# A four-layer graph network: message sweeps written out, with the node work cut into chunks inside them

## The chip, the cores and the metric

The kernel runs on one core of one Trainium2 chip. The metric is the time of one execution on the device in microseconds (us), as a median of runs; lower is better. Five engines work beside one another and meet through semaphores: PE multiplies matrices, DVE (VectorE) and ACT (ScalarE) work on elements, POOL (GpSimd) here issues the gathers by index, and SP issues the other loads and stores. The words group, tile, sweep and chunk are used as defined in the section on the kernel.

## What is computed

There are 12,500 nodes with 32 features each and 200,000 edges, sorted by their destination. `edge_attr_32` holds 32 features of each edge. Four layers follow one another, each on a normalised copy of `x`; every layer gathers the features of the source node of each edge and adds something made from them into the destination node.

```python
h = jnp.maximum(_layernorm(x), 0.0)
x = x + relu(concat([h, segment_sum(h[src], dst) / maximum(cnt, 1)]) @ W + b)      # layer 0
h = jnp.maximum(_layernorm(x), 0.0)
out = hid = relu(h @ lin0_w.T + lin0_b)                                            # layer 1
w_e = (relu(edge_attr @ en1_w.T + en1_b) @ en2_w.T + en2_b).reshape(-1, 32, 32)
for _ in range(6):
    msg = einsum('ei,eio->eo', out[src], w_e)
    m = relu(segment_sum(msg, dst) + conv_bias)
    out = hid = gru_cell(m, hid)
x = x + out
h = jnp.maximum(_layernorm(x), 0.0)                                                # layer 2
x = x + (1 + eps) * h + segment_sum(relu(h[src] + edge_attr), dst)
h = jnp.maximum(_layernorm(x), 0.0)                                                # layer 3
deg = segment_sum(where(src != dst, 1, 0), dst) + 1
x = x + (segment_sum(w * dis[src] * h[src], dst) + dis * h) * dis                  # dis = 1/sqrt(deg)
```

Every pass over all edges is a sweep: one for layer 0 (kind 0), six for layer 1 (kind 1), one each for layers 2 and 3 (kinds 2 and 3), nine in all.

## The kernel before

**Tiling.** 128 edges make a tile, 10 tiles a group. There are 1563 tiles, so 157 groups, the last with 3 tiles. A first stage (lines 175 to 342) loads the inputs, ranks the edges inside each tile, finds the first node of each group (`base`) and decides with `dense` whether the destinations lie close enough together for the dense form; with these inputs they do. All else here is the dense form. The other form, for scattered destinations, stands behind a branch that isn't taken.

**A sweep** is `dense_phase(kind)` (line 830), called by `message_sums` (line 1171). In step s each engine does its share of group s. SP loads the group's table of source indices `idxb` (line 870) and its edge data. POOL does one small addition (`pool_tick`, line 912) that carries its waits, then 10 indirect DMAs (line 915): each gathers 128 rows of 32 features from the table `feat` in DRAM into `xg`, which has four buffers. So POOL may start group g when PE is done with the sums of group g - 4 (`e_s1`). In kind 1, DVE spreads each tile (`xm`, line 946), PE multiplies it with the edges' hidden values (line 1013), ACT takes the product out of one of four PSUM banks (line 1134), and PE combines a group with 64 small products (line 1030), folds it and chains it to the group before (lines 1040 to 1050). In kinds 0, 2 and 3 a 0/1 matrix `member` (line 968) times the gathered rows (line 1071) gives the sums; ahead of it kind 2 adds the edge features and cuts at zero (lines 975, 979), and kind 3 multiplies by the weights (line 983), all with both operands in SBUF. ACT stores each group's window of 128 node sums to `nodesum` in DRAM (line 1115), one after the other. `sweep` (line 842) writes out the first eight groups; the groups from 8 on are a loop over four groups at a time.

**Between sweeps** all engines meet. POOL clears some 40 semaphores (`close`, line 112), SP loads the whole of `nodesum` into `agg` (line 1165), the engines meet again, and a node phase works on all 12,500 nodes, held as 125 partitions by 100 nodes. After kind 1 it is the GRU cell (lines 1372 to 1438): 25 rounds of two transposes, two copies by ACT and four products (`products`, line 1208), with gates on DVE and ACT in five chunks; each chunk's new features go to `feat` (line 1419). After kind 0 there are two node blocks, after the last kind 1 the GRU and a norm (line 1446), after kind 2 one norm block, and at the end a store of the output (line 1494). Then the engines meet, and the next sweep's index load and gathers begin. The gathers of a sweep read `feat` at random, so the whole of it has to be written first.

```python
with eng.Fori(2, G // 4) as m:                 # sweep, line 849
    for r in range(4):
        step(m * 4 + r, m * 2 + r // 2, r % 2, m, r)
```

Of the kernel before, what the change touches and what calls it, by code (L numbers as in the profile page):

```python
# [20 lines left out]
EDGES = 128  # L21
W = 12
# [10 lines left out]
ZROW = G * SL  # L33
PAD_DST = 1 << 20
WIN = 128
EPS = 1e-5


def bass_gnn(nc, x, srcg, src_t, dst_t, dst_rows, ef_e, ef_t, w0, b0, lin0, lin0_b, en1, en1_b,
# [3 lines left out]
    with ExitStack() as ctx:  # L43
# [18 lines left out]
        nodew = dram("nodew", (N + WIN, 2))  # L62
        homes = dram("homes", (MAXP, P, NB), i32)

# [4 lines left out]
        w_t = sb("w_t", [128, T])  # L69
        xcur = sb("xcur", [P, NB, D])  # L70
# [5 lines left out]
        gbase_i = sb("gbase_i", [1, G], i32)  # L76
        iota_n = sb("iota_n", [128, WIN])
# [57 lines left out]
        with ExitStack() as ph:  # L135
# [29 lines left out]
            maxshift = sbp("maxshift", [1, 1])  # L165
            sub = ExitStack()
# [3 lines left out]
            tcol_i = sub.enter_context(nc.sbuf_tensor("tcol_i", [128, 2, T], i32))  # L170
# [4 lines left out]
            with nc.Block() as block:  # L175
                @block.sync
                def _(sp):
                    sp.dma_start(drow_i[:, :, :], dst_rows.rearrange("(r p) e -> p r e", p=128)).then_inc(s_in, 16)
                    sp.dma_start(tcol_i[:, 0, :], src_t[:, :]).then_inc(s_in, 16)
                    sp.dma_start(tcol_i[:, 1, :], dst_t[:, :]).then_inc(s_in, 16)  # L180
                    sp.dma_start(tbc_i[:, :], dst_t[0:1, :].to_broadcast([128, T])).then_inc(s_in, 16)
                    sp.dma_start(xcur[:, :, :], x.rearrange("(p b) d -> p b d", p=P)).then_inc(s_in, 16)
# [30 lines left out]
                def _(pool):  # L213
# [11 lines left out]
                    pool.wait_ge(s_pool, 7)  # L225
# [4 lines left out]
                    pool.wait_ge(s_pool, 9)  # L230

                @block.vector
                def _(dve):
# [9 lines left out]
                    dve.tensor_tensor(w_t[:, :], tcol_i[:, 0, :], tcol_i[:, 1, :], ALU.not_equal)  # L243
# [4 lines left out]
                    for r in range(RB):  # L248
# [17 lines left out]
                                      tcol_i[:, 1, :].rearrange("p (g j) -> p g j", j=GT),  # L266
# [5 lines left out]
                    dve.wait_ge(s_pool, 9)  # L272
                    dve.tensor_scalar(gsel[:, :, 1:2].rearrange("p g o -> p (g o)"), shift[:, :], part[:, 0:1], None,
                                      ALU.is_equal)
                    link(dve.tensor_reduce(maxshift[:, :], shift[0:1, :], AX.X, ALU.max))

# [7 lines left out]
                @block.tensor  # L284
                def _(pe):
                    pe.wait_ge(s_pool, 9)
# [15 lines left out]
            with nc.Block() as block:  # L302
# [8 lines left out]
                def _(dve):  # L311
# [20 lines left out]
                    link(dve.tensor_tensor(okf[:, 0:1], okf[:, 0:1], okf[:, 2:3], ALU.mult))  # L332
                    link(dve.tensor_copy(dense[:, :], okf[:, 0:1]))
# [21 lines left out]
            with nc.If(is_dense < 1):  # L355
# [59 lines left out]
                with nc.Fori(0, passes) as p:  # L415
                    with nc.Block() as block:
# [54 lines left out]
        gs = sb("gs", [128, 2, 1 + WIN])  # L471
# [19 lines left out]
        (e_rk, e_oh, e_mat, e_pay, e_xm, e_pt, e_s1, e_g, e_sx, e_s2, e_cs, e_ch, e_cp, e_cz, e_tk, e_hp, e_hr, e_w1, e_cq, e_ct, e_gs, e_io) = [sem(n) for n in (  # L491
# [3 lines left out]
            "hidden_in_psum", "hidden_ready", "en1_in", "transposed_in_psum", "transposed_evacuated", "group_row_copied", "iota_in_psum")]  # L495
        edge_sems = (*e_idx, *e_ld, *e_ef, *e_hs, *e_nc, e_hp, e_hr, e_cq, e_ct, e_gs, *e_st, e_rk, e_oh, e_mat, e_pay, e_xm, e_pt, e_s1, e_g, e_sx, e_s2, e_cs,
                     e_ch, e_cp, e_cz, e_tk, e_io)
# [332 lines left out]
        def dense_phase(kind):  # L830

            n_st = 32 if kind == 0 else 16
            lag = 3 if kind == 1 else 1
            DW = D + 2 if kind == 0 else D

            member = gb[:, :, :, :].rearrange("p b i s -> p (b i s)")[:, 0:2 * GT * WIN].rearrange(
                "p (b j n) -> p b j n", b=2, j=GT)
            xe = gb[:, :, :, :].rearrange("p b i s -> p (b i s)")[:, 2 * GT * WIN:2 * GT * WIN + 4 * GT * DW].rearrange(
                "p (r j d) -> p r j d", r=4, j=GT) if kind == 0 else xg
            n_set = 3 if kind < 2 else 2  # L840

            def sweep(eng, step):

                def one(s):
                    step(s, s // 2, s % 2, s // 4, s % 4)

                for s in range(8):
                    one(s)
                with eng.Fori(2, G // 4) as m:
                    for r in range(4):  # L850
                        step(m * 4 + r, m * 2 + r // 2, r % 2, m, r)
                for s in range(G // 4 * 4, G + lag):
                    one(s)

            def back(k, n, b):

                return n + (b - k) // 2, (b - k) % 2

            def inside(g):
                return not isinstance(g, int) or 0 <= g < G  # L860

            def n_tiles(g):
                return T_REAL - GT * (G - 1) if isinstance(g, int) and g == G - 1 else GT

            with nc.Block() as block:
                @block.sync
                def _(sp):
                    def indices(g, m, r):
                        wait(sp, e_ga[r], m * (16 * GT))
                        sp.dma_start(idxb[:, r, :], srcg[bass.ds(g, 1), :, :].rearrange("o q t -> (o q) t")  # L870
                                     ).then_inc(e_idx[r], 16)

                    def features(g, b):
# [18 lines left out]
                    def step(s, n, b, m, r):  # L892
# [4 lines left out]
                        if inside(s):  # L897
                            features(s, b)
# [635 lines left out]
```

## Time and profile before

| what | us |
|---|---|
| median of 3 runs (18844.76 to 18879.12) | 18844.86 |
| the profiled execution's own time | 18857.28 |
| its span, from first to last instruction | 18855.4 |
| busy: PE, DVE, ACT, POOL | 13715.2, 7715.7, 6060.3, 13627.9 |
| mean granted TensorE clock | 0.822 |

The profile describes one execution. Its rows give busy times, the idle time ahead of an instruction with what ended it (`<-issue` means that the profile shows nothing that it waited for), and windows. POOL's gathers count as busy while POOL writes their descriptors; the data land later.

### The profile page before, as it was taken

To read this page: it belongs to the slowest core of one execution; us is meant where nothing else is said; L and a number is where in the kernel's file an instruction comes from. 1 tells how busy PE (TensorE), PEld (TensorE's weight loads), DVE (VectorE), ACT (ScalarE), POOL (GpSimd) and SP (SyncE) were. 2 spreads that over 40 slices of the span, in tenths; PEclk is the share of its full clock that TensorE was granted. 3 is DMA by queue.
4 is the path that set the end of the run, shared out by engine and by line. 5 is a ranking of instruction groups with operands and counts; after the bars stand their busy time and mean duration, and the time that the engine had idled before them with its cause. 6 is when DMAs were issued, how large, how long until landed. Compare 5 with 4: busy or idle time off the path is not lost. (4 is left out here: it accounts for less than half of the span.)

```text
span 18855.4 us, 347831 instructions
## 1 busy us (share of the span) xinstructions
PE 13715.2 (73%) x105836; PEld 10015.8 (53%) x105836; DVE 7715.7 (41%) x15834; ACT 6060.3 (32%) x17350; POOL 13627.9 (72%) x15495
## 2 busy tenths in 40 slices
PE   4777688888888788878888788878888333333333
PEld 4666555555555555555555555555555333333333
DVE  2111255545555455545555455545555211121111
ACT  0111244444444444444444444444444000000000
POOL 5777577766777577757777577757777577767776
PEclk9999999988999899989999899989999555555555
DMA  3444222222222222222222222222222111110000
GB/s 74 79 81 80 66 68 66 68 64 61 68 67 67 59 67 67 68 59 67 68 66 68 59 67 67 66 59 68 68 66 64 31 28 27 28 25 15 15 15 20
DMA packets 1216409, 1077.21 MB, mean 57 GB/s; under 512 B 808924, under 2 KB 1059275, under 8 KB 1214257
## 3 DMA queue, kind: packets, MB, share of 16 engines
q1 hardware_dynamic: 517300, 716.31, 12.0%
q0 software_dynamic: 450144, 231.37, 8.8%
q10 hardware_dynamic: 248688, 126.31, 2.2%
q8 instruction: 116, 1.90, 0.0%
q14 instruction: 161, 1.32, 0.0%
HBM read 927.17 MB, written 145.58 MB: 57 GB/s over the span
## 5 line engine op out<-in xcount | busy, mean ns | idle before, releaser
L915 POOL DMA_INDIRECT xg<-feat,idxb x12504 | 11888.0, 951 | 3615.3 <-issue 3433.1
L1013 PE MATMUL bank<-xm,ehg 128*128 128x384 f32 x18756 | 7345.1, 550 | 1591.1 <-DVE xm L946 1506.9
L946 DVE SCALAR_TENSOR_TENSOR xm<-bank,rk,xg 128x384 f32<-128x384 f32 x9378 | 5468.8, 614 | 5366.8 <-DMA xg<-feat,idxb 4176.3
L1013 PEld LDWEIGHTS bank<-xm,ehg 128*128 128x128 f32 x18756 | 3930.1, 216 | 4502.6 <-issue 2508.0
L1134 ACT ACTIVATE gb<-bank 128x384 f32<-128x384 f32 x9378 | 4446.4, 492 | 3823.0 <-PE bank L1013 3820.5
L1071 PE MATMUL bank<-xg,gb 128*128 128x32 f32 x6252 | 1392.1, 401 | 2601.1 <-DVE xg L983 1308.5
L1071 PEld LDWEIGHTS bank<-xg,gb 128*128 128x128 f32 x6252 | 1357.1, 331 | 2636.0 <-issue 2631.6
L915 POOL DMA_INDIRECT gb<-feat,idxb x1563 | 1478.6, 946 | 452.0 <-issue 431.8
L1030 PE MATMUL bank<-gb,w 128*32 128x120 f32 x60288 | 1740.5, 267 | 4.9 <-ACT ct L1148 4.9
L1111 ACT ACTIVATE cp<-bank 128x32 f32<-128x32 f32 (+1 forms) x471 | 93.6, 199 | 5041.6 <-PE bank L1078 5039.7
L955 DVE COPY gs<-gsel 128x2 f32 (+1 forms) x1413 | 255.5, 181 | 3397.6 <-PE bank L1078 3336.8
L1030 PEld LDWEIGHTS bank<-gb,w 128*32 128x32 f32 x60288 | 1500.3, 110 | 37.3 <-issue 5.4
L1142 ACT ACTIVATE sx<-bank 32x36 f32<-32x36 f32 (+1 forms) x3768 | 704.2, 187 | 2348.8 <-PE bank L1041 2315.1
L1071 PE MATMUL bank<-gb 128*128 128x34 f32 x3126 | 696.7, 406 | 517.8 <-issue 387.4
L912 POOL TENSOR_TENSOR pool_tick<-pool_tick 1x1 f32<-1x1 f32 x1413 | 259.0, 183 | 1046.1 <-DMA idxb<-in_srcg 931.6
L1071 PEld LDWEIGHTS bank<-gb 128*128 128x128 f32 x3126 | 678.7, 331 | 626.7 <-issue 626.5
L1019 PEld LDWEIGHTS bank<-onehot,xg 128*128 128x128 f32 (+1 forms) x5628 | 746.1, 172 | 300.0
L1058 PE MATMUL bank<-en_bd,eft 65*128 65x256 f32 x1570 | 724.4, 648 | 97.1 <-DMA eft<-in_ef_t 97.1
L1019 PE MATMUL bank<-onehot,xg 128*128 128x48 f32 (+1 forms) x5628 | 718.9, 247 | 0.0
L968 DVE TENSOR_TENSOR gb<-bank,dstrel_t 128x1280 f32<-128x1280 f32 x471 | 702.2, 1491 | 0.0
L1058 PEld LDWEIGHTS bank<-en_bd,eft 65*128 65x128 f32 x1570 | 509.0, 336 | 210.1 <-issue 97.4
L1125 ACT ACTIVATE ehg<-bank 128x512 f32<-128x512 f32 (+1 forms) x471 | 213.9, 526 | 702.2 <-PE bank L1058 702.2
(154 smaller groups left out, 6216.6 us busy)
## 6 DMA issues: line engine op xcount, KB each, us to landing
ehg<-ehid SPq DMA_DIRECT2D x942, 640.0 KB
xg<-feat,idxb POOLq DMA_INDIRECT x12504
ehid<-ehg ACTq DMA_DIRECT2D x157, 640.0 KB
eft<-in_ef_t SPq DMA_DIRECT2D x157, 160.0 KB, 3.3
ehg<-in_ef_e SPq DMA_DIRECT2D x157, 160.0 KB
gb<-feat,idxb POOLq DMA_INDIRECT x1563
idxb<-in_srcg SPq DMA_DIRECT2D x1413, 5.0 KB
nodesum<-cp ACTq DMA_DIRECT2D x1413, 16.0 KB
```

The costliest lines, as they stand in the source:

```text
L912: pool.tensor_tensor(pool_tick[0:1, b:b + 1], pool_tick[0:1, 2:3], pool_tick[0:1, 3:4], ALU.add).then_inc(e_tk, 1)
L915: pool.indirect_dma_start(out=xe[:, r, j, 0:D], out_offset=None, in_=feat[:, :], in_offset=bass.IndirectOffsetOnAxis(ap=idxb[:, r, j:j + 1 ...
L946: dve.scalar_tensor_tensor(xm[:, q, :].rearrange("p (i w) -> p i w", w=W), ps[7][:, None, 0:W].to_broadcast([128, D, W]), rk[:, b, j:j + 1 ...
L955: dve.tensor_copy(gs[:, b, 0:2], gsel[:, bass.ds(g, 1), :].rearrange("p g c -> p (g c)")).then_inc(e_oh if kind != 1 else e_gs, 1)
L968: dve.tensor_tensor(member[:, b, :, :], ps[7][:, None, 0:WIN].to_broadcast([128, GT, WIN]), dstrel_t[:, bass.ds(g * GT, GT), None].to_broa ...
L1013: pe.matmul(ps[q][:, 0:D * W], lhsT=ehg[:, b, KF * j:KF * j + KF], rhs=xm[:, q, :], start=True, stop=True).then_inc(e_pt, 1)
L1019: last = pe.matmul(ps[4][0:D * k, W * j:W * (j + k)], lhsT=xg[:, r, j:j + k, :].rearrange("p j d -> p (j d)"), rhs=onehot[:, b, W * j:W * ...
L1030: last = pe.matmul(ps[5][D * c:D * c + D, 0:SL], lhsT=w2[:, k + c, :], rhs=gb[:, b, k + c, :], start=(k == 0), stop=(k == D - 4))
L1058: last = pe.matmul(ps[q // 2][:, 2 * KF * (q % 2):2 * KF * (q % 2) + 2 * KF], lhsT=eft[:, b, EDGES * q:EDGES * q + EDGES], rhs=en1_bd[:, : ...
L1071: last = pe.matmul(ps[4 + 2 * b][:, 0:DW], lhsT=member[:, b, j, :], rhs=xe[:, r, j, :], start=(j == 0), stop=False)
L1134: act.activation(gb[:, b, :, W * j:W * j + W], ps[(GT * b + j) % 4][:, 0:D * W].rearrange("p (i w) -> p i w", w=W), ACT.Copy).then_inc(e_g, 1)
L1142: last = act.activation(cols(sx4[rows, b, :]), cols(ps[4][rows, 0:SL]), ACT.Copy)
```

## The change

A function `dense_sweep` takes the place of `dense_phase` and of the node phases between sweeps.

- **Written out.** All 157 groups of each kind are written out, with no loop inside a sweep. Kind 1 is written out twice (from table `feat2` to `feat` and back), and a loop runs the pair three times.
- **Index table resident.** The sources of all edges stay in SBUF (`src_idx`), also the slots' nodes (`slotcol`); the loads of `idxb` and `ncol` and the tick are gone.
- **Chunks.** A node's row changes its place: 25 chunks of 500 nodes (125 partitions by 4). Chunk c begins at step `sums_for(c) + lag + 2`, when its sums are stored, and goes through load, transposes, products, gates and store in the steps after, between the engines' work on later groups. The features go to the second table, so that the sweep's gathers still read the old one. PE's products of edges use three banks instead of four (bank 3 is for node products, and part of bank 5 for transposes).
- **Fewer operands in SBUF.** Kind 2 adds the edge features from PSUM, where ACT copies them; kind 3 folds the 0/1 weights into `dstrel_t` once (two instructions on 1570 columns), so line 983 has no successor.
- **In-order queues.** On SP a chunk's load waits for the store of its last group, and its store for DVE. On DVE the node work of a step stands ahead of the group's own; in kind 1 it waits for PE's products (step 2 of a chunk), ACT's sigmoid (step 3) and tanh (step 4). On PE `turn` (two transposes) stands ahead of `combine`, and `multiply` (the products with the node weights) behind it. On ACT the copies of the transposes stand ahead of a group's last copies, sigmoid and tanh at the end of a step.
- **Rest.** `x` and whole tables are moved in pieces of 4 nodes (512 bytes) instead of 100 nodes. The sums of kind 0 and its two counts go to one table, in one store. The dense form is now chosen only if every chunk's sums are complete where `sums_for` says.

```diff
+def sums_for(c):
+    return min(G, 25 * (c // 4) + (8, 14, 20, 27)[c % 4])
...
-                    sp.dma_start(xcur[:, :, :], x.rearrange("(p b) d -> p b d", p=P)).then_inc(s_in, 16)
+                    sp.dma_start(xcur[:, :, :].rearrange("p (c b) d -> p c (b d)", b=CB),
+                                 x.rearrange("(c p b) d -> p c (b d)", p=P, b=CB)).then_inc(s_in, 16)
...
+                    for r in range(4):
+                        first_at = sums_for(r)
+                        dve.tensor_tensor(whole[:, r, :], base[0:1, first_at:first_at + 126:25], chunk_end[:, r, :],
+                                          ALU.is_ge)
...
+        def dense_sweep(kind, feat_in, feat_out):
+            lag = 3 if kind == 1 else 1
+            store_at = {0: 8, 1: 6, 2: 3, 3: 2}[kind]
+            turned_at = {0: (1, 4), 1: (0,), 2: (), 3: ()}[kind]
+            def start_step(c):
+                return sums_for(c) + lag + 2
+            last_step = start_step(NCH - 1) + store_at
...
+                @block.sync
...
+                    for s in range(last_step + 1):
+                        if s < G:
+                            features(s, s % 2)
+                        c = chunk_at(s, 0)
+                        if c is not None:
+                            last = sums_for(c) - 1
+                            sp.wait_ge(e_st[last % 2], 16 * (last // 2 + 1))
...
+                            sp.dma_start(c_sum[:, c % 2, :, :] if kind == 0 else c_agg[:, c % 2, :, :],
+                                         table[CN * c:CN * c + CN, :].rearrange("(p b) d -> p b d", p=P)
+                                         ).then_inc(n_ld[c % 2], 16)
+                        c = chunk_at(s, store_at)
+                        if c is not None:
+                            sp.wait_ge(n_hs, c + 1)
...
+                                sp.dma_start(feat_out[CN * c:CN * c + CN, :].rearrange("(p b) d -> p (b d)", p=P),
+                                             in_chunk(hcur, c).rearrange("p b d -> p (b d)")).then_inc(n_fs, 16)
+                    sp.wait_ge(n_fs, 16 * NCH)
...
+                @block.gpsimd
+                def _(pool):
+                    for g in range(G):
+                        wait(pool, e_s1, g - 3)
+                        for j in range(n_tiles(g)):
+                            t = GT * g + j
+                            pool.indirect_dma_start(out=xe[:, g % 4, j, 0:D], out_offset=None, in_=feat_in[:, :],
+                                                    in_offset=bass.IndirectOffsetOnAxis(ap=src_idx[:, t:t + 1], axis=0)
+                                                    ).then_inc(e_ga[g % 4], 16)
...
+                @block.vector
...
+                    if kind == 3:
+                        link(dve.tensor_tensor(dstrel_t[:, :], dstrel_t[:, :], w_t[:, :], ALU.mult))
+                        link(dve.scalar_tensor_tensor(dstrel_t[:, :], w_t[:, :], -1.0, dstrel_t[:, :], ALU.add, ALU.add))
...
+                        if kind == 2:
+                            dve.wait_ge(e_ga[r], gathered(g))
+                            dve.wait_ge(e_hr, g + 1)
+                            dve.tensor_tensor(xg[:, r, 0:nt, :], xg[:, r, 0:nt, :],
+                                              ps[b][:, 0:nt * D].rearrange("p (j d) -> p j d", d=D), ALU.add
+                                              ).then_inc(e_xm, 1)
...
+                    def node_stage1(s):
+                        c = chunk_at(s, 2)
+                        if c is not None:
+                            b = c % 2
+                            dve.wait_ge(n_mm, c + 1)
...
+                        c = chunk_at(s, 3)
+                        if c is not None:
+                            b = c % 2
+                            dve.wait_ge(n_mc, c + 1)
+                            dve.wait_ge(n_av, 2 * c + 1)
+                            link(dve.tensor_tensor(c_hn[:, b, :, :], c_rz[:, b, :, 0:D], c_hn[:, b, :, :], ALU.mult))
+                            dve.tensor_tensor(c_hn[:, b, :, :], c_hn[:, b, :, :], c_in[:, b, :, :], ALU.add).then_inc(n_va, 1)
+                        c = chunk_at(s, 4)
+                        if c is not None:
+                            b, hc, tc = c % 2, in_chunk(hcur, c), in_chunk(tmp, c)
+                            dve.wait_ge(n_av, 2 * c + 2)
+                            link(dve.tensor_tensor(tc, hc, c_hn[:, b, :, :], ALU.subtract))
+                            link(dve.tensor_tensor(tc, tc, c_rz[:, b, :, D:2 * D], ALU.mult))
+                            dve.tensor_tensor(hc, tc, c_hn[:, b, :, :], ALU.add).then_inc(n_hs, 1)
...
+                    for s in range(last_step + 1):
+                        node_stage(s)
+                        if kind == 1:
+                            if s < G:
+                                spread(s)
...
+                @block.tensor
...
+                            wait(pe, e_g, t - 2)
+                            pe.matmul(ps[t % 3][:, 0:D * W], lhsT=ehg[:, b, KF * j:KF * j + KF], rhs=xm[:, t % 4, :],
+                                      start=True, stop=True).then_inc(e_pt, 1)
...
+                    for s in range(last_step + 1):
...
+                        for k in range(n_turn):
+                            c = chunk_at(s, turned_at[k])
+                            if c is not None:
+                                turn(c, k, s)
+                        if kind == 1 and 0 <= s - 1 < G:
+                            combine(s - 1, s)
+                        for k in range(n_turn):
+                            c = chunk_at(s, turned_at[k] + 1)
+                            if c is not None:
+                                multiply(c, k)
...
+            dense_sweep(0, feat, feat2)
+            with nc.Fori(0, STEPS // 2) as _pair:
+                dense_sweep(1, feat2, feat)
+                dense_sweep(1, feat, feat2)
...
+            dense_sweep(2, feat2, feat)
+            dense_sweep(3, feat, None)
```

## Rows read from the trace of the kernel before

**Rows 1.** The page, part 1: busy time of each engine, with its share of the span.
```profile
PE 13715.2 (73%) x105836; PEld 10015.8 (53%) x105836; DVE 7715.7 (41%) x15834; ACT 6060.3 (32%) x17350; POOL 13627.9 (72%) x15495
```

**Rows 2.** Groups by line: busy us, mean ns; then idle before, and its releaser.
```profile
L915 POOL DMA_INDIRECT xg<-feat,idxb x12504 | 11888.0, 951 | 3615.3 <-issue 3433.1 <-DMA idxb<-in_srcg 23.5 <-DMA xg<-feat,idxb 1.8
...
L1013 PE MATMUL bank<-xm,ehg 128*128 128x384 f32 x18756 | 7345.1, 550 | 1591.1 <-DVE xm L946 1506.9 <-ACT gb L1134 77.0
...
L912 POOL TENSOR_TENSOR pool_tick<-pool_tick 1x1 f32<-1x1 f32 x1413 | 259.0, 183 | 1046.1 <-DMA idxb<-in_srcg 931.6 <-issue 91.0
...
L1393 DVE TENSOR_TENSOR hn<-gb,hn 125x640 f32<-125x640 f32 x30 | 24.4, 814 | 0.0
```

**Rows 3.** Timeline of POOL inside a sweep of kind 1: start, length, line, idle before.
```profile
4902.62 0.94 POOL L915 DMA_INDIRECT xg<-feat,idxb  x1 [0.30 <-issue]
...
4903.87 0.94 POOL L915 DMA_INDIRECT xg<-feat,idxb  x1 [0.30 <-issue]
```

**Rows 4.** Windows: stretch, length; busy us (count) of PE, PEld, DVE, ACT, POOL; clock, DMA.
```profile
151.00:2113.00 1962.00, 1444.20 (x4966) 1224.01 (x4964) 267.52 (x462) 243.22 (x622) 1506.90 (x1720) 1.00 0.41 80
...
2234.00:4195.00 1961.00, 1719.19 (x15101) 1155.80 (x15101) 1038.95 (x2169) 920.34 (x2623) 1506.71 (x1718) 0.91 0.25 67
...
14740.00:16726.00 1986.00, 756.39 (x3411) 739.18 (x3412) 381.80 (x623) 30.55 (x154) 1531.63 (x1719) 0.50 0.14 28
...
16807.00:18799.00 1992.00, 757.06 (x3414) 739.84 (x3414) 329.81 (x467) 30.55 (x154) 1537.70 (x1719) 0.50 0.09 15
...
4311.40:4411.40 100.00, 73.22 (x539) 47.70 (x543) 46.38 (x94) 41.61 (x107) 76.89 (x87) 0.81 0.25 67
...
4900.00:5000.00 100.00, 89.42 (x814) 60.38 (x817) 54.07 (x112) 47.41 (x137) 76.96 (x88) 0.91 0.25 67
```

**Rows 5.** Timeline of all engines, from one sweep of kind 1 to the next.
```profile
6272.56 0.94 POOL L915 DMA_INDIRECT xg<-feat,idxb  x1 [0.30 <-issue]
...
6299.70 0.34 ACTq L1115 DMA_DIRECT2D nodesum<-cp  x1
...
6304.97 0.26 SPq L1165 DMA_DIRECT2D agg<-nodesum  x1
...
6323.50 0.47 PE L1222 MATMUL bank<-ident,agg 125*128 125x125 f32 x1 [26.46 <-issue]
...
6328.91 0.42 DVE L1380 TENSOR_TENSOR gb<-bank,bias_ih 125x256 f32<-125x256 f32 x1 [34.00 <-PE bank L1230]
...
6377.51 0.82 DVE L1404 TENSOR_TENSOR hcur<-tmp,hn 125x640 f32<-125x640 f32 x1
...
6391.84 0.18 POOL L912 TENSOR_TENSOR pool_tick<-pool_tick 1x1 f32<-1x1 f32 x1 [118.35 <-DMA idxb<-in_srcg]
```

**Rows 6.** Timeline at the start, and between sweeps of other kinds.
```profile
151.55 0.18 POOL L912 TENSOR_TENSOR pool_tick<-pool_tick 1x1 f32<-1x1 f32 x1 [91.02 <-issue]
...
2233.72 0.18 POOL L912 TENSOR_TENSOR pool_tick<-pool_tick 1x1 f32<-1x1 f32 x1 [120.30 <-DMA idxb<-in_srcg]
...
14697.98 3.49 DVE L1446 TENSOR_TENSOR xcur<-xcur,hcur 125x3200 f32<-125x3200 f32 x1 [6.69 <-PEq L119]
...
14739.69 0.18 POOL L912 TENSOR_TENSOR pool_tick<-pool_tick 1x1 f32<-1x1 f32 x1 [151.35 <-DMA idxb<-in_srcg]
...
16737.60 0.34 ACTq L1115 DMA_DIRECT2D nodesum<-cp  x1
...
16806.62 0.18 POOL L912 TENSOR_TENSOR pool_tick<-pool_tick 1x1 f32<-1x1 f32 x1 [79.76 <-DMA idxb<-in_srcg]
```

**Rows 7.** DMA issues by line: count, KB each, median us from issue to landing.
```profile
eft<-in_ef_t SPq DMA_DIRECT2D x157, 160.0 KB, 3.3
```

**Rows 8.** Timeline of DVE and POOL in the sweeps of kinds 2 and 3.
```profile
15008.44 1.08 POOL L915 DMA_INDIRECT xg<-feat,idxb  x1 [0.30 <-issue]
...
17011.33 0.49 DVE L983 TENSOR_TENSOR xg<-xg,w_t 128x320 f32<-128x320 f32 x1 [5.37 <-DMA xg<-feat,idxb]
...
17011.47 1.18 POOL L915 DMA_INDIRECT xg<-feat,idxb  x1 [0.30 <-issue]
```

More of the change, by code:

```diff
@@ L33 @@
 ZROW = G * SL
+NCH = 25
+CB = 4
+CN = P * CB
 PAD_DST = 1 << 20
@@ L165, in bass_gnn @@
             maxshift = sbp("maxshift", [1, 1])
+            chunk_end = sbp("chunk_end", [1, 4, 6])
+            whole = sbp("whole", [1, 4, 6])
+            allwhole = sbp("allwhole", [1, 1])
             sub = ExitStack()
@@ L987, in step @@
-                    def step(s, n, b, m, r):
-                        if kind == 1:
-                            if inside(s):
-                                spread(s, n, b, m, r)
-                            if inside(s - 2):
-                                window(s - 2, *back(2, n, b))
-                        elif inside(s):
-                            window(s, n, b)
-                            messages(s, n, b, m, r)
-                    sweep(dve, step)
-                @block.tensor
@@ new lines, in _ @@
+                    dve.memset(agg[:, :, :], 0.0)
+                    dve.memset(aggw[:, :, :], 0.0)
+                    dve.tensor_copy(iw0[:, :], iota_w[:, 0:1]).then_inc(n_ad, 1)
+                    dve.wait_ge(n_ad, 1)
+                    dve.tensor_scalar(iota_w[:, :], iota_w[:, :], iw0[:, 0:1], None, ALU.subtract).then_inc(n_ad, 1)
+                    dve.wait_ge(n_ad, 2)
+            close((n_ad,))
+            with nc.Fori(0, passes) as p:
+                edge_phase(kind, p)
+                bring_home(kind, p)
@@ new lines, in _ @@
+                    dve.memset(eft[2 * D:2 * D + 1, :, :], 1.0).then_inc(e_w1, 1)
+                    dve.tensor_tensor(bias_ih[:, 0:2 * D], bias_ih[:, 0:2 * D], bias_hh[:, 0:2 * D], ALU.add)
+                    norm(dve, link, 1)
+                    dve.memset(mean[:, 0:1], 0.0).then_inc(m_st, 1)
+                    dve.wait_ge(m_tr, 1)
+                    dve.tensor_copy(slotcol[:, 0:128], ps[0][0:SL, 0:128])
+                    dve.tensor_copy(slotcol[:, 128:G], ps[0][0:SL, 128:G])
+                @block.scalar
@@ new lines, in bass_gnn, with _ @@
+            close(node_sems)
+            dense_sweep(0, feat, feat2)
+            with nc.Fori(0, STEPS // 2) as _pair:
+                dense_sweep(1, feat2, feat)
+                dense_sweep(1, feat, feat2)
+            with nc.Block() as block:
+                @block.vector
+                def _(dve):
+                    link = Chain(dve, m_ch)
+                    link(dve.tensor_tensor(xcur[:, :, :], xcur[:, :, :], hcur[:, :, :], ALU.add))
+                    link(dve.tensor_scalar(eps_sb[:, :], eps_sb[:, :], 1.0, None, ALU.add))
+                    norm(dve, link, 1)
+                    dve.memset(mean[:, 0:1], 0.0).then_inc(m_st, 1)
+                @block.scalar
+                def _(act):
+                    root(act, 1)
+                @block.sync
+                def _(sp):
+                    store_whole(sp, feat2, 1)
```

1151 lines of the change are left out of this document (655 added, 496 removed).

## The prediction, made before the changed kernel was run

> **What bounds the kernel now.** I read the page's busy times first. PE is busiest by a hair (73%) and POOL next (72%) [rows 1]. A PE that shows 73% overlaps its own instructions, so this alone decides nothing, and I asked which engine never waits for another. That is the second view, the groups by line: the gathers of line 915 have an idle time of 3615 us, and 3433 of it is "issue", which means that POOL waited for nothing that the profile shows [rows 2]. PE's largest group waits 1591 us, nearly all for the spread tiles of DVE, and those wait for the gathers [rows 2]. The timeline shows the rhythm: a gather takes 0.94 us, 0.30 passes, the next begins, 1.25 from start to start [rows 3]. With 1563 gathers a sweep this is 1563 x 1.25 = 1954 us; the windows laid on the sweeps are 1962 us for kind 0 and 1961 for the first kind 1 (the other five: 1962), with 1718 to 1720 POOL instructions in each, which are 1563 gathers and 157 ticks [rows 4]. Sweeps with quite different work on PE thus last alike: **each sweep is as long as POOL's gathers**. Kinds 2 and 3 are longer, 1986 and 1992 [rows 4], and the cause is below.
>
> The nine sweeps are 1962 + 1961 + 5 x 1962 + 1986 + 1992 = 17,711 us of the span of 18,855. The other 1144 us have no gather in them. POOL's idle time ahead of the first tick of each sweep lays them out: 152 until the first, 120 after kind 0, 118 between two kinds 1 [rows 5], 151 ahead of kind 2, 80 ahead of kind 3 [rows 6]; 56 follow the last gather, and what is left, 585, is five passages between kinds 1 of some 117.
>
> **The change, part by part.** The sum is made against the profiled execution, 18,857.3 us; the median is 12 below it.
>
> *Passages between sweeps.* I take one between two kinds 1 apart [rows 5]. The last gather begins at 6272.6, the last sums are stored at 6299.7, so 27 us are the sweep's own drain; about 2 more for the landing. The load of all sums is issued at 6305.0, and PE starts the node phase at 6323.5: 18.5. The node phase lasts until 6378.3: 55. Then 13.5 for the last store, the meeting and the load of indices. The change leaves of this the drain, and for the last chunk alone a load, a chain and a store. A 64 KB transfer is nearest to the 160 KB load that lands in 3.3 us [rows 7]; I take 2.5 for the load, 3 for the store. The chain: from the first transposes to the first addition it was 5.4 with a table load in it [rows 5]; then sigmoid, two products or sums, tanh and three more, seven short instructions. One of 125 x 640 takes 0.81 [rows 2] and one of 128 x 320 takes 0.49 [rows 8], so one of 128 columns 0.30: with the hand-offs some 3. I take 8 for all. The chunk before it shares the last steps of PE and ACT: 2. Clearing the semaphores, meeting and the first gather: 5.0 between last sums and reload in rows 5, less the 2 of landing, more for the eleven added semaphores and the loop's jump in two of five: 5. Sum 29 + 2.5 + 8 + 3 + 2 + 5 = 50 (bounds 40 and 80). Five times: 585 to **250**.
>
> The others likewise. After kind 0 the drain lies between that of kind 2 (16,737.6 against the sweep's end at 16,726 [rows 4, 6], 12) and that of kind 1 (27): 20; the chain has two rounds of products and a norm, 10.5; with 2.5, 3 and 5 it is 41 instead of 120. Ahead of kind 2 the passage of 50 remains and the norm block of the whole table, from 14,698.0 to 14,739.7 [rows 6], 42 and about 3 for pieces of 512 bytes less the index load: 95 instead of 151. Ahead of kind 3: 12 + 2 + 2.5 + 4.5 + 3 + 5 = 29 instead of 80. The end: 28 instead of 56. The start loses the wait for the first index load and gains smaller pieces, a few comparisons and the transposed slot table: 157 instead of 152 (bounds 145 and 175, as no row shows pieces of 512 bytes of `x`). In sum 250 + 41 + 95 + 29 + 28 + 157 = 600 instead of 1144: **-544**.
>
> *The tick and the index loads.* Of 1962 us a sweep, 1954 are gathers at their pitch; the tick may cost all of the other 8 or none, as the wait on `e_s1` stays. The group's first gather follows the tick directly, so I take 7, nine times: **-63** (bounds 0 and -72).
>
> *Kinds 2 and 3.* In kind 3 an instruction of DVE with both operands in SBUF (0.49 us) starts 0.14 ahead of a gather, and that gather takes 1.18 instead of 0.94; in kind 2 a gather beside such a one takes 1.08 [rows 8]. 157 groups with some 0.2 of this are the 24 and 30 us by which these sweeps exceed 1962. The change takes one operand to PSUM in kind 2 and drops the instruction in kind 3: **-54** (bounds -54 and 0, if kind 2's cut at zero is what delays).
>
> *The same again, added.* The node work puts instructions with two SBUF operands beside the gathers: per chunk 5 in kind 0, 5 in kind 1, 6 in kind 2, 3 in kind 3, so 25 x (5 + 6 x 5 + 6 + 3) = 1100, of 0.30 us each, and two long ones at the start of kind 3. In rows 8 the gather was held from about 0.11 after its start to the end of DVE's instruction. An instruction of 0.30 at any place in a pitch of 1.25 meets that with a chance of 0.30 / 1.25 = 0.24 and then costs 0.15 on average: 1100 x 0.036 = **+40**. Bounds: 0, if none meets, and 1100 x 0.30 = 330, if each costs all of itself. I take the end near 0, since rows 8 show half an instruction at a phase that is bad each time. The Trainium skill (SBUF — State Buffer, section "Who interferes with whom") says that of such a DVE instruction and a GpSimd one that reads SBUF the second waits until the first is through; rows 8 agree in kind but show a loss of 0.24, not 0.49. By that rule alone the sum would go by the upper bound.
>
> *Costed at nothing.* PE gains two transposes and four products per chunk, in 25 of 157 groups; the 1.7 us that it idles per group (1591 us over 942 groups [rows 2]) cover them, and were they gone, three groups of gathered buffers would have to run out before POOL waits. Three banks instead of four: PE would wait for ACT's copy of the tile three before; the same 1.7 cover it. SP's new loads and stores wait for stores of groups long past. DVE's node work stands ahead of a group's spreading and waits for PE and ACT; it delays the spreading by a few us in three of some six groups, and the others give 1.7 each back.
>
> Sum: -544 - 63 - 54 + 40 = -621, so 18,236 for the profiled execution and 12 less for the median: **18,225**.
>
> **Rivals.** (1) *DVE holds the gathers to the full.* For it: rows 8, and groups of 10 gathers keep a fixed phase to DVE, so a bad phase repeats. Against: kind 1 has DVE instructions all through, with PSUM operands, at an even pitch. 18,225 + 290 = 18,515. Chance 0.10.
>
> (2) *The passages shrink less*, as the last chunk's hand-offs or table loads cost more: 15 more in eight of them is 18,345. Chance 0.17.
>
> (3) *Node work doesn't keep up in kind 1.* If DVE's three waits per chunk lose 12 us and the six groups give back 6 x 1.7 = 10, 150 chunks lose 2 each: 18,525. Against: the last of the three ends well inside a group's 12.5 us. Chance 0.05.
>
> (4) *Slower than before: the code doesn't arrive in time.* Today eight groups are straight code and the rest a loop; afterwards all are. If PE stalled once a group in kind 1 for a fetch that isn't ahead, at the 3.3 us of the nearest transfer [rows 7], (3.3 - 1.7) x 942 = 1507 come on top: 19,730. It decides from 1.7 + 621 / 942 = 2.4 us a group on. Against: the first 100 us of a sweep, all straight code, hold 87 POOL instructions, a stretch of the loop 88 [rows 4]. Only eight groups have been seen, so 0.04.
>
> (5) *It doesn't do what it says*, if the new test chose the other form. With these inputs the destinations leave at least 86 nodes of room at each of the 24 chunk ends tested: no chance.
>
> **How the numbers follow.** The forecast as worked out has 0.62, and 0.02 is left for still less time. The low end takes the contention at 0, the tick at 8 and six us less in nine passages: 18,120. The high end takes rivals 1 and 2 in: 18,520, with a little over 1 in 10 outside. A difference of under 0.2% can't be told from none here. All cases but (4) are faster by more: 0.94; 0.02 for losses that just cancel the gain, 0.04 slower.
>
> **What would show it.** Right: POOL idle for 45 to 55 us between two kinds 1; windows of 1955 to 1965 on every sweep, kinds 2 and 3 among them; a mean gather of 0.95 us. Rival 1 shows as gathers over 1.0 us beside node work, (2) as longer idle times of POOL between the sweeps, (3) as POOL waiting for PE's sums inside kind 1, (4) as PE idle on "issue" there with gaps at even distances. The forecast is wrong if the gathers keep no pitch of 1.25, or if more than 80 us remain between two kinds 1.

## The result and the profile after

The changed kernel takes 18,571.5 us (median of 4 runs, 18,569.07 to 18,573.8); the kernel before takes 18,846.0. The ratio is 0.9853, with a 95% interval of 0.9840 to 0.9867. The direction was as forecast, the size not: 274 us less instead of 621, and the time lies above the end of the range, 18,520. The profiled execution takes 18,569.07 us with a span of 18,567.1, 333 more than the 18,236 of the sum.

The page of the changed kernel, busy times, answers to [rows 1] and settles little. The groups by line answer to [rows 2], and the waits of two engines say more: POOL waits for PE's sums (line 1250), up to 4.0 us at a time, and DVE has three new waits that come to some 800 to 1060 us each over the whole run.

```profile
PE 13405.4 (72%) x105838; PEld 9640.0 (52%) x105838; DVE 7313.2 (39%) x14618; ACT 6222.9 (34%) x17806; POOL 13283.8 (72%) x14083
```

Waits of POOL, then of DVE, in the changed kernel (total us, times, longest):

```profile
POOL xg L1054 <- issue: 3922.9, 12378, 75.8
...
POOL xg L1054 <- POOLq L130: 386.0, 6, 113.3
POOL xg L1054 <- PE bank L1250: 321.4, 111, 4.0
```

```profile
DVE c_hn L1182 <- ACT c_rz L1465: 1063.6, 150, 8.8
DVE tmp L1188 <- ACT c_hn L1469: 1013.0, 150, 7.6
DVE c_rz L1170 <- PE bank L1345: 804.3, 150, 5.6
```

The windows on the sweeps, from the first gather's start to the last one's end, answer to [rows 4]: kind 0, three of the six of kind 1, kinds 2 and 3.

```profile
154.00:2105.45 1951.45, 1488.38 (x5186) 1223.14 (x5186) 326.20 (x708) 266.98 (x714) 1475.35 (x1563) 1.00 0.29 82
2138.00:4137.10 1999.10, 1692.05 (x15143) 1135.58 (x15144) 1005.97 (x2020) 945.27 (x2688) 1475.80 (x1563) 0.92 0.26 68
4208.20:6208.90 2000.70, 1694.19 (x15142) 1136.81 (x15143) 1006.17 (x2020) 943.26 (x2686) 1475.45 (x1563) 0.92 0.26 68
6284.30:8284.30 2000.00, 1695.27 (x15143) 1137.31 (x15144) 1005.81 (x2020) 945.69 (x2688) 1475.61 (x1563) 0.91 0.26 68
...
14613.20:16564.00 1950.80, 720.49 (x3414) 687.42 (x3415) 415.12 (x728) 103.49 (x333) 1474.69 (x1563) 0.50 0.15 30
16591.20:18544.60 1953.40, 721.65 (x3419) 688.57 (x3420) 258.46 (x231) 30.48 (x154) 1477.27 (x1563) 0.50 0.11 16
```

Kinds 0, 2 and 3 came out at the gathers' pitch, 1951 to 1953. Kind 1 did not: POOL is busy for the same 1475 us, but its six sweeps last 1998 to 2001. The timeline of POOL in the third of them shows where the 48 us lie:

```profile
7007.47 0.94 POOL L1054 DMA_INDIRECT xg<-feat,src_idx  x1 [0.30 <-issue]
7012.31 0.94 POOL L1054 DMA_INDIRECT xg<-feat,src_idx  x1 [3.90 <-PE bank L1250]
7013.56 0.94 POOL L1054 DMA_INDIRECT xg<-feat,src_idx  x1 [0.30 <-issue]
```

From group 58 on (in some sweeps 52), the first gather of every sixth or seventh group waits like this, 16 or 17 times a sweep, most of them 1.5 to 3.9 us. All four gather buffers are full, and PE has not finished the oldest. The distance between two such waits is that between two chunks. The passage that ends the same sweep, answering to [rows 5]:

```profile
8283.35 0.94 POOL L1054 DMA_INDIRECT xg<-feat,src_idx  x1 [0.30 <-issue]
...
8336.91 0.34 ACTq L1396 DMA_DIRECT2D nodesum<-cp  x1
8338.38 0.26 SPq L1034 DMA_DIRECT2D c_agg<-nodesum  x1
...
8340.77 0.44 PE L1320 MATMUL bank<-ident,c_agg 125*128 125x125 f32 x1 [6.06 <-DMA c_agg<-nodesum]
...
8348.02 0.29 DVE L1190 TENSOR_TENSOR hcur<-tmp,c_hn 125x128 f32<-125x128 f32 x1
8355.41 0.94 POOL L1054 DMA_INDIRECT xg<-feat,src_idx  x1 [71.11 <-POOLq L130]
```

The last sums are stored 53.6 us after the last gather, where it was 27.1 before [rows 5]. What follows, load, chain, store, meeting and first gather, takes 18.5. In all:

| POOL's idle time, us | before | forecast | after |
|---|---|---|---|
| until the first gather | 152 | 157 | 154 |
| kind 0 to kind 1 | 120 | 41 | 32.5 |
| kind 1 to kind 1, five times | 118 | 50 | 71.1, 75.3, 71.1, 75.8, 70.9 |
| kind 1 to kind 2 | 151 | 95 | 113.3 |
| kind 2 to kind 3 | 80 | 29 | 27.2 |
| after the last gather | 56 | 28 | 22.6 |

### The profile page after: what moved, and what is told of

The parts are those of the page before. It is cut to its first block and busy times, and to the rows that moved or that the text cites. A ratio compares the mean times of both kernels' runs of the same rounds, so it can differ in the third digit from the quotient of the medians.

```text
span 18567.1 us, 294201 instructions
## 1 busy us (share of the span) xinstructions
PE 13405.4 (72%) x105838; PEld 9640.0 (52%) x105838; DVE 7313.2 (39%) x14618; ACT 6222.9 (34%) x17806; POOL 13283.8 (72%) x14083
## 5 line engine op out<-in xcount | busy, mean ns | idle before, releaser
L1054 POOL DMA_INDIRECT xg<-feat,src_idx x12504 | 11805.9, 944 | 4633.1 <-issue 3922.9
L1244 PE MATMUL bank<-xm,ehg 128*128 128x384 f32 x18756 | 7122.8, 536 | 1935.6 <-DVE xm L1085 1610.4
L1085 DVE SCALAR_TENSOR_TENSOR xm<-bank,rank_t,xg 128x384 f32<-128x384 f32 x9378 | 5484.8, 613 | 3228.6 <-PE bank L1244 2657.1
L1244 PEld LDWEIGHTS bank<-xm,ehg 128*128 128x128 f32 x18756 | 3800.2, 209 | 4773.4 <-DVE onehot L1078 1358.0
L1421 ACT ACTIVATE gb<-bank 128x384 f32<-128x384 f32 x9378 | 4503.6, 491 | 3605.8 <-PE bank L1244 3591.4
L1054 POOL DMA_INDIRECT gb<-feat,src_idx x1563 | 1475.4, 944 | 564.2 <-issue 475.8
L1108 DVE TENSOR_TENSOR xg<-xg,bank 128x320 f32<-128x320 f32 (+1 forms) x157 | 76.2, 486 | 1367.5 <-DMA xg<-feat,src_idx 1367.5
L1182 DVE TENSOR_TENSOR c_hn<-c_rz,c_hn 125x128 f32<-125x128 f32 x150 | 43.9, 293 | 1063.6 <-ACT c_rz L1465 1063.6
L1188 DVE TENSOR_TENSOR tmp<-hcur,c_hn 125x128 f32<-125x128 f32 x150 | 43.8, 292 | 1013.0 <-ACT c_hn L1469 1013.0
```

The costliest lines, as they stand in the source:

```text
L1054: pool.indirect_dma_start(out=xe[:, g % 4, j, 0:D], out_offset=None, in_=feat_in[:, :], in_offset=bass.IndirectOffsetOnAxis(ap=src_idx[:, ...
L1085: dve.scalar_tensor_tensor(xm[:, t % 4, :].rearrange("p (i w) -> p i w", w=W), ps[7][:, None, 0:W].to_broadcast([128, D, W]), rank_t[:, t: ...
L1108: dve.tensor_tensor(xg[:, r, 0:nt, :], xg[:, r, 0:nt, :], ps[b][:, 0:nt * D].rearrange("p (j d) -> p j d", d=D), ALU.add).then_inc(e_xm, 1)
L1244: pe.matmul(ps[t % 3][:, 0:D * W], lhsT=ehg[:, b, KF * j:KF * j + KF], rhs=xm[:, t % 4, :], start=True, stop=True).then_inc(e_pt, 1)
L1421: act.activation(gb[:, b, :, W * j:W * j + W], ps[t % 3][:, 0:D * W].rearrange("p (i w) -> p i w", w=W), ACT.Copy).then_inc(e_g, 1)
```

## The experiments

The theory formed from these rows, called A: in kind 1 DVE's node work waits for PE and ACT in front of the next group's spreading, and what a chunk loses by that is more than its groups give back. The steps can be read from the timeline of DVE and PE, changed kernel, around the chunk that begins in step 57. `same` (line 1093) comes once a group, right behind the spreading, and so serves as a clock.

```profile
7041.64 0.36 DVE L1093 TENSOR_SCALAR same<-iota_n,gsel,slotcol 120x128 f32<-120x128 f32 x1
...
7053.18 0.34 DVE L1093 TENSOR_SCALAR same<-iota_n,gsel,slotcol 120x128 f32<-120x128 f32 x1
7059.10 0.42 DVE L1170 TENSOR_TENSOR c_rz<-bank,bias_ih 125x256 f32<-125x256 f32 x1 [5.58 <-PE bank L1345]
...
7065.57 0.34 DVE L1093 TENSOR_SCALAR same<-iota_n,gsel,slotcol 120x128 f32<-120x128 f32 x1
7073.38 0.29 DVE L1182 TENSOR_TENSOR c_hn<-c_rz,c_hn 125x128 f32<-125x128 f32 x1 [7.47 <-ACT c_rz L1465]
...
7074.10 2.18 DVE L1085 SCALAR_TENSOR_TENSOR xm<-bank,rank_t,xg 128x384 f32<-128x384 f32 x4
...
7081.34 0.34 DVE L1093 TENSOR_SCALAR same<-iota_n,gsel,slotcol 120x128 f32<-120x128 f32 x1
...
7088.98 0.29 DVE L1188 TENSOR_TENSOR tmp<-hcur,c_hn 125x128 f32<-125x128 f32 x1 [7.31 <-ACT c_hn L1469]
...
7098.14 0.34 DVE L1093 TENSOR_SCALAR same<-iota_n,gsel,slotcol 120x128 f32<-120x128 f32 x1
...
7108.90 0.34 DVE L1093 TENSOR_SCALAR same<-iota_n,gsel,slotcol 120x128 f32<-120x128 f32 x1
...
7119.64 0.38 DVE L1093 TENSOR_SCALAR same<-iota_n,gsel,slotcol 120x128 f32<-120x128 f32 x1
```

```profile
7070.64 0.22 PE L1282 MATMUL bank<-cp,gsel 128*1 128x32 f32 x2
7074.96 1.65 PE L1244 MATMUL bank<-xm,ehg 128*128 128x384 f32 x3 [4.10 <-DVE xm L1085]
```

A group without node work takes 10.74 us (7108.90 to 7119.64), so it gives back 12.49 - 10.74 = 1.75 when there is a backlog: the 1.7 of the prediction. The groups of steps 58 to 61 take 11.54, 12.39, 15.77 and 16.80: with 10.74 taken off each, the chunk loses 13.5 us (up to 14.1 at others). In step 60 ACT does the sigmoid last of all, behind its share of PE's group; DVE waits for it in front of the spreading, and PE stands idle for 4.1 us. In step 61 DVE waits for tanh in the same way. With 25 chunks on 157 groups a chunk has some 6.25 groups, which give back 10.9. So each chunk leaves some 3 us of backlog. At first the buffers take it up; once they are used up, POOL pays it.

### Node work behind the spreading

```diff
                     for s in range(last_step + 1):
-                        node_stage(s)
+                        if kind != 1:
+                            node_stage(s)
                         if kind == 1:
                             if s < G:
                                 spread(s)
+                            node_stage(s)
```

> In kind 1 DVE does a group's spreading first and the node work of that step behind it; nothing else is changed. Theory A (the waits of DVE for PE's products, sigmoid and tanh stand in front of the spreading, PE runs dry, and the chunk's loss of about 14 us is over the 10.9 that 6.25 groups give back at 12.49 - 10.74 us each): the 16 or 17 stalls of 1.5 to 3.9 us per sweep go, each sweep of kind 1 lasts 1950 from first to last gather instead of 1997 to 2000, PE is no more behind at the end, so the last sums are stored some 27 us after the last gather instead of 53.6, and the passages between sweeps of kind 1 fall from 72 to 77 to 46 to 51. In sum 6 x 48 + 6 x 26 less: 18,571 - 444 = about 18,125 us. Theory B (PE's added products and transposes, or three banks instead of four, make PE the bound of kind 1): the stalls stay and the time stays within 30 us of 18,571. Theory C (the passages are long because of the last chunk's own chain and not because of the backlog): sweeps of 1950, but passages still above 65: about 18,270.

Measured: 18,124.9 us (18,121.0 to 18,130.5), ratio 0.9618 (0.9602 to 0.9635). The kind 1 windows are 1951 to 1952. POOL's waits for PE are 28.3 us in 93 times, none over 0.3, the ordinary pause; DVE's three waits have shrunk from 1063.6, 1013.0 and 804.3 to 27.5, 4.5 and 38.3.

```profile
2138.50:4090.30 1951.80, 1701.76 (x15338) 1143.43 (x15339) 1021.06 (x2047) 949.75 (x2722) 1475.69 (x1563) 0.94 0.27 70
...
6136.00:8087.40 1951.40, 1702.00 (x15339) 1143.89 (x15340) 1018.79 (x2047) 950.24 (x2723) 1475.28 (x1563) 0.93 0.27 70
```

```profile
4089.32 0.94 POOL L1054 DMA_INDIRECT xg<-feat,src_idx  x1 [0.30 <-issue]
...
4114.74 0.34 ACTq L1398 DMA_DIRECT2D nodesum<-cp  x1
...
4133.19 0.94 POOL L1054 DMA_INDIRECT xg<-feat,src_idx  x1 [42.93 <-POOLq L130]
```

The last sums are stored 25.4 us after the last gather instead of 53.6, and the passage is 42.9 instead of 71.1, though the 18.5 us behind the sums are the same. The five passages are 42.7 to 51.6. B falls, as PE does the same work on three banks without a stall; C falls, as the passage shrank by the backlog alone.

### The same work, but waited for later

```diff
-                        c = chunk_at(s, 3)
+                        c = chunk_at(s, 4)
                         if c is not None:
                             b = c % 2
                             dve.wait_ge(n_mc, c + 1)
...
-                        c = chunk_at(s, 4)
+                        c = chunk_at(s, 6)
                         if c is not None:
                             b, hc, tc = c % 2, in_chunk(hcur, c), in_chunk(tmp, c)
```

ACT's tanh moves from step 3 to 4 and the store from 6 to 8 with them.

> In kind 1 the node work stays in front of the spreading, but the part behind sigmoid comes one step later (fourth step of a chunk, was third), tanh one step later on ACT, and the part behind tanh two steps later (sixth, was fourth). Theory A (it is the wait and not the place): the groups of those steps lose no 5.6 and 6.0 us any more, the chunk's loss falls from 14.1 to some 2.5 and no stall is left: the same 18,125 us as with the work behind the spreading, within 20. Theory D (the place: DVE's own node instructions in front of the spreading, some 3.3 us of busy time per chunk and their hand-offs, are the loss): the stalls stay: within 60 us of 18,571.

Measured: 18,125.4 us (18,121.7 to 18,125.7), the same. The waits for sigmoid and tanh are 27.4 and 4.5 us; that for PE's products stays at 800.6 and costs nothing. So it was the wait and not the place, D falls.

### Only the part behind tanh goes behind

```diff
                         if kind == 1:
                             if s < G:
                                 spread(s)
+                            node_last1(s)
```

`node_last1` is the part from `chunk_at(s, 4)` on, cut out of `node_stage1`.

> In kind 1 only the part behind tanh goes behind the spreading; the waits for PE's products and for sigmoid stay in front. Theory A is one of a threshold: the chunk's loss falls from 14.1 to 8.0 us, under the 10.9 that its groups give back, so nothing adds up from chunk to chunk and the time is that without any such wait: about 18,130 us, within 25. A theory of shares (each wait costs what it holds up): 6.0 of 14.1 of the 446 us come back, so about 18,380 us.

Measured: 18,131.0 us (18,129.3 to 18,134.1), ratio 0.9622 (0.9606 to 0.9638). This was the sharpest of the tests. Waits of DVE in this kernel:

```profile
DVE c_hn L1182 <- ACT c_rz L1468: 1060.9, 150, 8.7
DVE c_rz L1170 <- PE bank L1348: 805.6, 150, 5.6
...
DVE tmp L1190 <- ACT c_hn L1472: 4.5, 12, 0.4
```

Two of the three waits are as long as in the changed kernel, and they cost some 6 us of 446 (the times overlap with those of the first experiment). One wait less brings the chunk under what its groups give back, and then the rest is free or nearly so. The theory of shares falls.

### No overlap at all in kind 1

```diff
             def start_step(c):
+                if kind == 1:
+                    return G + lag + 2 + 2 * c
                 return sums_for(c) + lag + 2
```

> In kind 1 all 25 chunks begin behind the last group, two steps apart; all else as in the changed kernel. What the overlap alone is worth: the sweeps of kind 1 fall to 1950 (no waits of DVE while groups are summed), the last sums are stored 27 us after the last gather, and then come 25 chunks. If three chunks are under way at a time, a chain of some 10 us each gives about 4.5 per chunk, 112 in all, and a passage of some 147 instead of 72 to 77: 18,571 - 291 + 6 x 74 = about 18,725 us. If the chunks follow one another without overlap among themselves, 10 us each: a passage of 285 and about 19,550. Theory B (PE's work or the banks bound kind 1 whatever the node work does) would keep sweeps over 1990 even so.

Measured: 18,484.9 us, one run beside 18,846.9 for the kernel before. The sweeps fell to 1951 as expected, but the five passages are 102.6 to 113.1, not 147 (the one ahead of kind 2 is 149), and so this kernel takes 87 us less than the changed one. My 4.5 us per chunk was too much; the chunks' stores on SP's queue are 2.54 us apart:

```profile
4125.77 0.26 SPq L1046 DMA_DIRECT2D feat<-hcur  x1
4126.12 0.29 SPq L1036 DMA_DIRECT2D c_agg<-nodesum  x1
4128.31 0.26 SPq L1046 DMA_DIRECT2D feat<-hcur  x1
4128.66 0.29 SPq L1036 DMA_DIRECT2D c_agg<-nodesum  x1
4130.85 0.26 SPq L1046 DMA_DIRECT2D feat<-hcur  x1
```

The overlap of kind 1, for which the chunks were made, thus cost more than it gave as it was ordered; ordered otherwise it gives 360.

### Tick and SBUF operands back

```diff
                         wait(pool, e_s1, g - 3)
+                        if kind == 0:
+                            wait(pool, e_tk, g - 1)
+                            pool.tensor_tensor(pool_tick[0:1, g % 2:g % 2 + 1], pool_tick[0:1, 2:3], pool_tick[0:1, 3:4],
+                                               ALU.add).then_inc(e_tk, 1)
...
-                                              ps[b][:, 0:nt * D].rearrange("p (j d) -> p j d", d=D), ALU.add
+                                              ehg[:, b, 0:nt * D].rearrange("p (j d) -> p j d", d=D), ALU.add
...
+                        if kind == 3:
+                            dve.wait_ge(e_ga[r], gathered(g))
+                            dve.tensor_tensor(xg[:, r, 0:nt, :], xg[:, r, 0:nt, :],
+                                              w_t[:, GT * g:GT * g + nt, None].to_broadcast([128, nt, D]), ALU.mult
+                                              ).then_inc(e_pay, 1)
```

> Kind 0 gets the small addition on POOL back ahead of each group; kind 2 adds the edge features from SBUF again (ACT's copy to PSUM stays but isn't read); kind 3 multiplies the gathered rows by the weights in SBUF again (which changes no result, as the folded weights stay). Kind 1 is untouched. By the steps of the prediction: sweep 0 from 1950.5 to 1957.5 (the tick costs 7), the sweep of kind 2 from 1949.8 to about 1974 and that of kind 3 from 1952.4 to about 1982, with gathers of 1.06 to 1.2 us next to DVE's instruction; the whole +60: 18,630 us. Rivals: the tick costs nothing and the resident table made the difference (sweep 0 stays at 1950.5); it was the cut at zero in kind 2 that held the gathers (kind 2 stays at 1950).

Measured: 18,637.1 us in one run; the windows of kinds 0, 2 and 3:

```profile
161.10:2121.90 1960.80, 1484.09 (x5178) 1219.87 (x5177) 324.62 (x705) 266.89 (x714) 1506.31 (x1719) 1.00 0.28 82
14622.60:16602.00 1979.40, 720.62 (x3415) 687.54 (x3416) 414.16 (x728) 103.41 (x333) 1503.32 (x1563) 0.50 0.14 29
16629.20:18610.50 1981.30, 720.93 (x3417) 687.85 (x3418) 318.77 (x387) 30.39 (x154) 1505.22 (x1563) 0.50 0.09 16
```

The tick costs 1960.80 - 1951.45 = 9.4 us, not 7: 0.044 of idle time a group, and the gather behind it takes 0.958 on average instead of 0.944. The operands cost 28.6 and 27.9. Both rivals fall; the cut at zero, which stayed as it was, has only one of its operands as a tensor in SBUF. In kind 3:

```profile
16644.60 0.49 DVE L1119 TENSOR_TENSOR xg<-xg,w_t 128x320 f32<-128x320 f32 x1 [10.59 <-DMA xg<-feat,src_idx]
16644.85 1.07 POOL L1058 DMA_INDIRECT xg<-feat,src_idx  x1 [0.30 <-issue]
...
16646.22 0.95 POOL L1058 DMA_INDIRECT xg<-feat,src_idx  x1 [0.30 <-issue]
```

DVE ends 0.24 us after the gather's start and the gather loses 0.13: it seems to be held from about 0.11 us after its start until DVE is through.

### The operands back, at another phase

This goes out from the kernel with the node work behind the spreading, with the operands of the last experiment.

```diff
+                        if kind >= 2:
+                            dve.wait_ge(e_ga[r], gathered(g))
+                            last = dve.tensor_tensor(member[:, b, ahead:GT, :],
...
+                        last.then_inc(e_mat, 1)
```

`ahead` is 7: the last three tiles of `member` are built behind the wait for the gathers.

> The kernel with the node work behind the spreading; besides, kinds 2 and 3 have their instructions with two SBUF operands back (the addition of the edge features; the product with the weights, which changes no result), but three tenths of the 0/1 matrix (PSUM operand, about 0.45 us) are built between the gathers' landing and that instruction, so that it starts about 0.5 us later against the gathers. Theory P (a gather is held only if such an instruction is under way at the moment about 0.1 us after the gather's start): the instruction now runs from about +0.3 to +0.8 us, holds nothing, the sweeps of kinds 2 and 3 stay at 1950 and 1952 and the time at about 18,125 us. Theory Q (whichever of the two comes second waits until the first is through, at any phase): kinds 2 and 3 last 1976 and 1980, and the time is about 18,180 us.

Measured: 18,126.7 us (18,123.5 to 18,133.8), the same as without the operands; the sweep of kind 3 lasts 1953, that of kind 2 1952.

```profile
16408.39 0.56 DVE L1108 TENSOR_TENSOR gb<-bank,dstrel_t 128x384 f32<-128x384 f32 x1 [10.57 <-DMA xg<-feat,src_idx]
16408.51 0.94 POOL L1054 DMA_INDIRECT xg<-feat,src_idx  x1 [0.30 <-issue]
16408.87 0.48 DVE L1121 TENSOR_TENSOR xg<-xg,w_t 128x320 f32<-128x320 f32 x1
```

The product lies wholly within the gather, from 0.36 to 0.84 us after its start, and neither is longer for it. Q falls, and P holds at this phase. But P is not the whole condition: in all nine traces there are 620 gathers in whose first 0.11 us such an instruction begins, so that it is under way at +0.11, and they take 0.944 us on average. A gather is held where DVE's instruction began before it: of the 1,146 with one that began at least 0.06 us earlier and ended later than +0.12, each lost the time from +0.13 to DVE's end, to within 0.02 us.

### A faster version

From the kernel with the node work behind the spreading; the loop over pairs becomes a Python `for`, and `close` clears runs of neighbouring semaphores:

```diff
-            for s in sems:
-                nc.gpsimd.sem_clear(s)
+            nums = sorted(s.num for s in sems)
+            first = 0
+            for k in range(1, len(nums) + 1):
+                if k == len(nums) or nums[k] != nums[k - 1] + 1:
+                    nc.gpsimd.sem_clear(range(nums[first], nums[k - 1] + 1))
+                    first = k
```

> The kernel with the node work behind the spreading; besides, the six sweeps of kind 1 are written out (no loop over pairs), and POOL clears semaphores with neighbouring numbers by one instruction each run of them instead of one by one. In its passages the jump of the loop costs some 8 us (52.0 and 52.6 against 43.9, 43.6, 45.9), twice; the clears are about 50 instructions at a distance of 0.066 us, 3.3 us in each of nine meetings. If both are on the path that sets the end: 18,125 - 16 - 30 = about 18,080 us, passages of kind 1 all at 40 to 43. If the clears are hidden beside other engines' ways to the meeting, or the code of the next sweep comes late without a jump too: 18,105 to 18,125, passages unchanged.

Measured: 18,092.7 us (18,089.9 to 18,094.8), ratio 0.9600 (0.9584 to 0.9616), 32 less instead of 46. From the first clear to the next gather it is now 1.9 to 2.2 us, where it was 4.4 to 4.7, and 8.7 to 9.6 with a jump. So both are on the path, but smaller than I had put them: about 2.5 in nine meetings and 4 to 5 at two jumps. The rest of the 8 us was not the jump: the last sums of a sweep come 25 to 29.4 us after its last gather, from one sweep to the next, in both kernels without a backlog.

## Why the prediction was wrong, point by point

**What bounds the kernel:** right. Every sweep without stalls lasts as long as its 1563 gathers at 1.249 us.

**The step that failed** stands under "costed at nothing": DVE's node work "delays the spreading by a few us in three of some six groups, and the others give 1.7 each back". The give-back was right (1.75), but I never added up the delay. It is 13.5 to 14.1 us a chunk, against 10.9. Over 150 chunks the excess is 390 to 480 us, and the kernel whose waits stand behind the spreading is 447 faster. Rival 3 described this, with 12 against 10, and I gave it 0.05 because the last of the three waits would end "well inside a group's 12.5 us". That is beside the point: PE starts the next group only when DVE has spread it, so a wait in front of the spreading counts from the moment at which PE runs dry, and what decides is the sum over a chunk. Of the 447, the stalls are 288 us; nearly all of the rest is the longer drain.

**The drain** failed by the same cause. I took 27 us over from [rows 5], as if the backlog at the end of a sweep were a property of the sweep; with the backlog of the stalls it is 53.6. Six such drains are some 159 us more; as the rest of the passages came out about 45 shorter (among them the chain and all that follows, 18.5 instead of 22.5 where the loop does not jump), all passages together are 114 us longer than forecast. Rival 2 priced longer passages, 15 each, but by another mechanism, the hand-offs of the last chunk.

**Tick:** right in kind, too small: kind 0 got 10 us shorter, not 7, and the tick put back cost 9.4.

**Contention:** +40 forecast, about 9 measured (what the 124 gathers longer than 0.96 us took beyond 0.944). The upper bound, and with it rival 1, was far off. The step that failed here is the chance of 0.24: it counted every instruction under way at +0.11, also those that begin after the gather and don't hold it. And the 0.49 that I held against [rows 8] should have been 0.35, what was left of DVE's instruction when the gather began.

**Kinds 2 and 3:** -54 forecast, -55 measured beside the tick. **Rival 4** (code that doesn't arrive) did not happen: a group in written-out code takes the same 10.74 us each time.

**The sum of the deviations.** Stalls aside, the nine windows got 148 us shorter, where the forecast had 63 + 54 - 40 = 77: 71 more. 288 + 114 - 71 = 331, where 333 were measured; the 2 I leave open. The errors partly cancelled, which was luck: without the waits the kernel takes 18,125 where the forecast had 18,225, so its other terms were together 100 us too high, and the stalls with the longer drain put 447 on top.

## What to carry to other kernels

An engine with slack absorbs a delay only as long as the delays of a period add up to less than the slack of that period: reckon both sums per period, not wait by wait, since below the threshold long waits cost next to nothing (1061 and 806 us of waiting on DVE for some 6 us of time) and above it every microsecond comes through, here about two thirds as stalls and a third as a longer drain at the end. In a queue that is worked in order, put work that waits for other engines behind what feeds the bottleneck's feeder, or ask for the result a step later. After such a change look first whether a new releaser stands ahead of the engine that sets the pace.

## What the runs showed of the hardware

A gather's instruction on POOL is held by a DVE instruction with two SBUF operands only if that began before the gather and is still under way about 0.11 us after the gather's start: 1.07 us instead of 0.94 at one phase, 0.94 at another, by nothing but a shift of some 0.6 us. DVE's instruction is not longer for beginning inside a gather: 0.291 us on average for 125x128 in the nine traces, 0.297 where it began ahead of one. The Trainium skill (SBUF — State Buffer, section "Who interferes with whom") lets such a pair contend over the shared read interface. The rows of the fifth experiment agree; those of the sixth show the two side by side with neither delayed, and here the measurement decides.

The jump back of the loop over pairs costs 4 to 5 us: the clearing of semaphores takes 3.4 us with it and 3.4 to 3.7 without, and the next gather comes 5.3 to 6.2 us after its end with it and 1.0 without. The Trainium skill (Runtime: NRT & Kernel Launch, section "Instruction fetch mechanics") says that a taken branch to code outside the fetched pages has to wait for its fetch; the rows agree. In the 10 us around the next sweep's first gather, DMA queues of the kind `instruction` carry ten packets with the jump (6276 to 6286 us, changed kernel) and one without (8346 to 8356); which of them POOL waited for is not shown.
